# Node tiles turned by VectorE in 32x32 blocks, in place of TensorE transposes, with y kept in four PSUM banks

### Which function is being tuned?

```python
edge_feat = concatenate([x[src], x[dst], edge_attr], -1)
h = mish(edge_feat @ W1 + b1)
messages = mish(h @ W2 + b2)
agg = segment_sum(messages, dst, num_segments=10000)
u = mish(concatenate([x, agg], -1) @ W3 + b3)   # the node stage starts here
y = x + (u @ W4 + b4)
r = (y - mean(y)) * rsqrt(var(y) + 1e-5) * gamma + beta
return layernorm(x + r)
```

### What does the change do?

The upper half of W3 and each tile of x are loaded with the feature blocks of 128 on groups of 32 partitions, in four transfers each. VectorE turns such a tile in one instruction, 32x32 block by block, into `x_turned`, which has the features on partitions in the order that W3's rows now have. ScalarE and VectorE split it from there. y stays in PSUM, in four banks in turn, where VectorE wrote it to `y_row` in SBUF before. The waits follow.

```diff
@@ places and banks
-    x_row = place("x_row", [P, RING, H], F32, at_ea_all)
+    x_block = place("x_block", [P, RING, KC, P], F32, at_ea_all)
+    x_turned = [place(f"x_turned{i}", [P, KC, P], F32, at_) for i, at_ in enumerate((at_w1e, at_w1e + H * 4, at_eat, at_ea))]
...
-        if isinstance(a, int) and a + k in (0, 1):
-            return BLOCK + 2 + a + k
-        if isinstance(a, int) and a + k >= SUMMED:
-            return (ROWS + 1, ROWS, TURN, TURN + 1, BLOCK + 2, BLOCK + 3)[a + k - SUMMED]
-        return ROWS + k % 2
+        if isinstance(a, int) and a + k >= NT - 3:
+            return (BLOCK + 2, BLOCK + 3, BLOCK)[a + k - NT + 3]
+        return (TURN, TURN + 1, ROWS, ROWS + 1)[k % 4]
@@ loads (SyncE)
-                sp.dma_start(x_row[0:nodes(a, k), k % RING, :], x[rows_of(a, k), :]).then_inc(x_in[k % RING], 16)
+                m, rows = nodes(a, k), rows_of(a, k)
+                for jj in range(KC):
+                    cols = slice(jj * P, (jj + 1) * P)
+                    if m == P:
+                        sp.dma_start(x_block[jj * SQ:(jj + 1) * SQ, k % RING, :, :],
+                                     x[rows, cols].rearrange("(i b) e -> b i e", b=SQ)).then_inc(x_in[k % RING], 16)
+                    else:
+                        sp.dma_start(x_block[jj * SQ:jj * SQ + m, k % RING, 0, :], x[rows, cols]).then_inc(x_in[k % RING], 16)
@@ TensorE: every call of turn_x goes, and
-            def turn_x(a, b, k):
-                pe.wait_ge(x_in[k % RING], 16 * (b * (UNROLL // RING) + k // RING + 1))
...
-                for c in range(KC):
-                    t = pe.transpose(ps[:, TURN + k % 2, c * P:(c + 1) * P],
-                                     x_row[:, k % RING, c * P:(c + 1) * P], ident)
-                t.then_inc(turned_node, 1)
...
-                elif isinstance(a, int) and a + k >= SUMMED + 2:
-                    pe.wait_ge(xt_split, NT)
-                elif past(a + k - 3):
-                    pe.wait_ge(y_ready, a + k - 1)
+                elif past(a + k - 3) and not (isinstance(a, int) and a + k >= NT - 3):
+                    pe.wait_ge(w_ready, a + k - 3)
@@ ScalarE, xt_hi
-                act.activation(xt[0][:, par, :, j * P:j * P + m],
-                               ps[:, TURN + k % 2, :].rearrange("p (c n) -> p c n", n=P)[:, :, 0:m],
-                               ACT.Copy).then_inc(xt_hi_ready, 1)
+                act.activation(xt[0][:, par, :, j * P:j * P + m], x_turned[k % RING][:, :, 0:m], ACT.Copy).then_inc(xt_hi_ready, 1)
@@ VectorE
+            def turn_x(a, b, k):
...
+                dve.wait_ge(x_in[k % RING], 16 * KC * (b * (UNROLL // RING) + k // RING + 1))
+                if past(a + k - RING + 1):
+                    dve.wait_ge(xt_split, a + k - RING + 1)
+                last = isinstance(a, int) and a + k == NT - 1
+                blocks = 1 if last else KC
+                dve.transpose(x_turned[k % RING][:, :, 0:blocks * SQ].rearrange("p c (i b) -> p c i b", b=SQ),
+                              x_block[:, k % RING, 0:blocks, :].rearrange("p i (c a) -> p c i a", a=SQ)).then_inc(turned_node, 1)
...
                 dve.tensor_tensor(xt[1][:, par, :, j * P:j * P + m],
-                                  ps[:, TURN + k % 2, :].rearrange("p (c n) -> p c n", n=P)[:, :, 0:m],
-                                  xt[0][:, par, :, j * P:j * P + m].bitcast(F32),
-                                  ALU.subtract).then_inc(xt_split, 1)
+                dve.tensor_tensor(xt[1][:, par, :, j * P:j * P + m], x_turned[k % RING][:, :, 0:m],
+                                  xt[0][:, par, :, j * P:j * P + m].bitcast(F32), ALU.subtract).then_inc(xt_split, 1)
...
             def residual(a, b, k):
-                y = y_row[:, k % UNROLL, :]
+                y = ps[:, o_bank(a, k), :]
...
-                dve.tensor_tensor(y, ps[:, o_bank(a, k), :], y, ALU.add).then_inc(y_ready, 1)
+                dve.tensor_tensor(y, y, y_row[:, k % UNROLL, :], ALU.add).then_inc(y_ready, 1)
@@ moments_1, norm_gamma and residual2 read y from ps in the same way; VectorE's step
                 if live(a, n - 3, NT):
                     norm_gamma(a, b, n - 3)
+                if live(a, n + 10, NT):
+                    turn_x(a, b, n + 10)
                 if live(a, n - 2, NT):
                     residual(a, b, n - 2)
```

More of the change, by code:

```diff
@@ L57, in gnn_kernel @@
     WARM = 18
+    SQ = 32
+    assert P == KC * SQ and 0 < REST <= SQ
     PT = NT + GT
@@ L126, in gnn_kernel @@
     w1 = [place(f"w1_{s}", [P, XC, H], F32R) for s in ("hi", "lo")]
+    at_w1e = at[0]
     w1e = [place(f"w1e_{s}", [P, H], F32R) for s in ("hi", "lo")]
@@ L129, in gnn_kernel @@
     ft = [place(f"ft_{s}", [P, XC, H], F32R) for s in ("hi", "lo")]
+    at_eat = at[0]
     eat = place("eat", [P, H], F32R)
@@ L407, in _ @@
             sp.wait_ge(turned_x, XC * NG)
-            sp.dma_start(w34_in[:, 0:KC, :], W3[0:H, :].rearrange("(c p) n -> p c n", p=P)).then_inc(loaded_w3a, 16)
+            for jj in range(KC):
+                sp.dma_start(w34_in[jj * SQ:(jj + 1) * SQ, 0:KC, :],
+                             W3[jj * P:(jj + 1) * P, :].rearrange("(c a) n -> a c n", a=SQ)).then_inc(loaded_w3a, 16)
             sp.dma_start(w34_in[:, KC:2 * KC, :], W4.rearrange("(c p) n -> p c n", p=P)).then_inc(loaded_w4, 16)
@@ L912, in last_group @@
                 z_tile(g - 1, 0)
-                turn_x(0, 0, 0)
-                turn_x(0, 0, 1)
                 z_tile(g - 1, 1)
                 sum_tile(g - 1, 0)
-                turn_x(0, 0, 2)
-                turn_x(0, 0, 3)
                 z_tile(g - 1, 2)
@@ L960, in last_rows @@
                     sum_tile_last(i)
-                turn_x(0, 0, 4)
-                turn_x(0, 0, 5)
                 w3_block(0, 0, 0)
-                turn_x(0, 0, 6)
-                turn_x(0, 0, 7)
                 w3_block(0, 0, 1)
@@ L995, in w3_block @@
                 else:
-                    pe.wait_ge(y_ready, k - 7)
+                    pe.wait_ge(ut_split, k - 7)
                 for c in range(KC):
@@ L1040, in step @@
                     w3_block(a, b, n + 4)
-                if live(a, n + 9, NT):
-                    turn_x(a, b, n + 9)
                 if live(a, n + 4, BLOCKS):
@@ L1056, in _ @@
             w3_block(0, 0, 4)
-            turn_x(0, 0, 8)
             w3_block(0, 0, 5)
@@ L1060, in _ @@
             turn_pre(0, 0, 5)
-            turn_x(0, 0, 9)
-            turn_x(0, 0, 10)
             w4_chunk(0, 0)
@@ L1071, in _ @@
             w4_chunk(1, 3)
-            turn_x(0, 0, 11)
             turn_pre(0, 0, 6)
@@ L1219, in last_group @@
                 xt_hi(0, 0, 3)
-                act.wait_ge(loaded_w3a, 16)
+                act.wait_ge(loaded_w3a, 16 * KC)
                 weight_hi(w3a[0][:, 0, :], w34_in[:, 0, :])
@@ L1603, in last_group @@
                 same_last_rows()
-                mish_blocks(g, 1, 3, before_last=lambda: (xt_lo(0, 0, 0), xt_lo(0, 0, 1)),
+                mish_blocks(g, 1, 3, before_last=lambda: (turn_x(0, 0, 0), turn_x(0, 0, 1), xt_lo(0, 0, 0), xt_lo(0, 0, 1)),
                             after_n=lambda b: z_lo(g - 1, 0) if b == KC - 1 else None)
                 z_lo(g - 1, 1)
+                turn_x(0, 0, 2)
+                turn_x(0, 0, 3)
                 xt_lo(0, 0, 2)
@@ L1626, in last_rows @@
                 for k in range(RING, 2 * RING):
+                    turn_x(0, 0, k)
                     xt_lo(0, 0, k)
@@ L1655, in _ @@
             M0 = NB * NG
+            def turn_x(a, b, k):
+                if isinstance(a, int) and a + k == 0:
+                    dve.wait_ge(block_done, NB * (NG - 1) + KC)
+                dve.wait_ge(x_in[k % RING], 16 * KC * (b * (UNROLL // RING) + k // RING + 1))
[5 more added lines that the diff above has]
+                              x_block[:, k % RING, 0:blocks, :].rearrange("p i (c a) -> p c i a", a=SQ)).then_inc(turned_node, 1)
             def xt_lo(a, b, k):
@@ L1659, in xt_lo @@
                 dve.wait_ge(xt_hi_ready, a + k + 1)
-                dve.tensor_tensor(xt[1][:, par, :, j * P:j * P + m],
-                                  ps[:, TURN + k % 2, :].rearrange("p (c n) -> p c n", n=P)[:, :, 0:m],
-                                  xt[0][:, par, :, j * P:j * P + m].bitcast(F32),
-                                  ALU.subtract).then_inc(xt_split, 1)
+                dve.tensor_tensor(xt[1][:, par, :, j * P:j * P + m], x_turned[k % RING][:, :, 0:m],
+                                  xt[0][:, par, :, j * P:j * P + m].bitcast(F32), ALU.subtract).then_inc(xt_split, 1)
             def block_held(a, b, k):
@@ L1686, in residual @@
             def residual(a, b, k):
-                y = y_row[:, k % UNROLL, :]
+                y = ps[:, o_bank(a, k), :]
                 dve.wait_ge(w4_done, a + k + 1)
                 dve.wait_ge(x_b4, a + k + 1)
-                dve.tensor_tensor(y, ps[:, o_bank(a, k), :], y, ALU.add).then_inc(y_ready, 1)
```

(23 more changed lines are left out.)

### What does the profiler show before the change?

One profiled execution on the slowest core, in us unless ns is written; L12 is line 12 of the kernel. 1 busy time (PEld: TensorE's weight loads), 2 busy tenths in 40 slices (PEclk: granted clock), 3 DMA queues, 4 the chain that ended last, 5 costly groups with the idle time before them and its releaser, 6 DMA issues. The chain is left out here.

```text
span 1060.8 us, 17082 instructions
## 1 busy us (share of the span) xinstructions
PE 1038.8 (98%) x5069; PEld 862.5 (81%) x5069; DVE 819.6 (77%) x1474; ACT 705.0 (66%) x1230; POOL 545.2 (51%) x722
## 2 busy tenths in 40 slices
PE   8899999999999999999999999999999999999996
PEld 7788888888888888888787788888888888888884
DVE  4786677675868585858746988889888888888887
ACT  3555464555555555554747878787878787888876
POOL 5221233232323233210153868686877787877787
PEclk9999999999999999999999999999999999999999
DMA  7799844232333233332456446454545455545422
GB/s 217 218 345 374 279 75 89 50 78 55 73 59 69 59 69 59 69 95 64 104 90 204 154 155 187 154 174 149 169 158 168 154 184 163 161 159 164 137 72 80
DMA packets 76580, 146.84 MB, mean 138 GB/s; under 512 B 9055, under 2 KB 12353, under 8 KB 76417
## 3 DMA queue, kind: packets, MB, share of 16 engines
q1 hardware_dynamic: 64382, 114.92, 33.6%
q0 software_dynamic: 12160, 31.46, 14.5%
HBM read 93.61 MB, written 52.74 MB: 138 GB/s over the span
## 5 line engine op out<-in xcount | busy, mean ns | idle before, releaser
L529 POOL DMA_INDIRECT pre_table<-agg,add_now x36 | 60.8, 1688 | 222.7 <-PE ps L760 105.8
L306 PE MATMUL ps<-w_hi,ut_hi 128*128 128x512 f32 x316 | 130.7, 414 | 0.0
L306 PE MATMUL ps<-ft_hi,w_hi 128*128 128x500 f32 x320 | 124.5, 389 | 1.1 <-DVE ft_lo L1471 1.1
L306 PE MATMUL ps<-xt_hi,w3a_hi 128*128 128x512 f32 (+1 forms) x320 | 123.8, 387 | 1.4 <-DVE xt_lo L1660 1.4
L308 PE MATMUL ps<-w_hi,ut_lo 128*128 128x512 f32 x316 | 124.2, 393 | 0.0
L307 PE MATMUL ps<-ft_lo,w_hi 128*128 128x500 f32 x320 | 124.0, 388 | 0.0
L308 PE MATMUL ps<-ft_hi,w_lo 128*128 128x500 f32 x320 | 124.0, 388 | 0.0
L308 PE MATMUL ps<-xt_hi,w3a_lo 128*128 128x512 f32 (+1 forms) x320 | 123.6, 386 | 0.0
L307 PE MATMUL ps<-w_lo,ut_hi 128*128 128x512 f32 x316 | 122.9, 389 | 0.0
L307 PE MATMUL ps<-xt_lo,w3a_hi 128*128 128x512 f32 (+1 forms) x320 | 122.9, 384 | 0.0
L599 POOL TENSOR_TENSOR x_again<-x_again,beta_row 128x512 f32<-128x512 f32 (+1 forms) x79 | 118.7, 1510 | 0.2
(11 more groups left out here) (150 smaller groups left out, 2786.4 us busy)
## 6 DMA issues: line engine op xcount, KB each, us to landing
pre_table<-b_row SPq DMA_DIRECT2D x20, 1024.0 KB, 5.5
x_row<-in_x SPq DMA_DIRECT2D x78, 256.0 KB, 4.0
x_again<-in_x SPq DMA_DIRECT2D x78, 256.0 KB, 2.8
pre_row<-pre_table SPq DMA_DIRECT2D x78, 256.0 KB, 4.2
out_rows<-o_row SPq DMA_DIRECT2D x78, 256.0 KB, 3.0
w_in<-in_L_gnn_W SPq DMA_DIRECT2D x5, 1024.0 KB, 7.8
dst_row<-dst_rows SPq DMA_DIRECT2D x9, 244.1 KB
ea_all<-in_edge_attr SPq DMA_DIRECT2D x1, 1125.0 KB
```

What stands on the lines that cost most here:

```text
L306: pe.matmul(out_, lhs[0], rhs[0], start=first, stop=False)
L529: pool.indirect_dma_start(out=pre, out_offset=bass.IndirectOffsetOnAxis(ap=add_now[:, j:j + 1], axis=0), in_=agg[:, j, :], in_offset=None, ...
```

### How long did it take before?

| what | value |
|---|---|
| median of three runs (lowest, highest) | 1062.79 us (1060.23, 1062.86) |
| the profiled execution's own time, its span | 1062.57 us, 1060.8 us |
| TensorE matmul (PE) busy | 1038.8 us, 98% |
| VectorE (DVE) busy | 819.6 us, 77% |
| ScalarE (ACT) busy | 705.0 us, 66% |
| GpSimd (POOL) busy | 545.2 us, 51% |
| transposes of x on TensorE, first and last start | 506.7 us, 1005.2 us |
| DMA, mean over the span | 138 GB/s |

### Did it help?

Change in run time: -1.8%.

| | before | after |
|---|---|---|
| median, us (lowest to highest) | 1061.59 (1060.23 to 1062.86) | 1042.15 (1041.93 to 1042.43) |
| span of the profiled execution, us | 1060.8 | 1040.4 |
| TensorE matmul busy, us | 1038.8 | 1007.7 |
| VectorE busy, us | 819.6 | 840.4 |
| GpSimd busy, us | 545.2 | 515.5 |

The ratio is 0.9817, with a 95% interval from 0.98 to 0.9834: 19.4 us less. Removed from TensorE were 79 x 0.44 = 35 us, so the question is where the other 15 us went.

The account below looks back on a forecast made before the run. TensorE was taken to bound the kernel: removing 79 x 0.44 = 35 us gives 1028 us if other engines keep up. With VectorE stretching in part, about 27 us were expected, giving 1036 us, range 1025 to 1056.

Parts of the forecast that it names:

- the 27 us forecast as the net gain: Whole kernel: steady-stage steps near 6.05 us plus TensorE's full gain in the dozen tiles turned before, about 27 us in all.
- the steady stage: Node stage once running: a step near 6.05 us, from 6.37, expecting part of a VectorE stretch of up to 0.4 us.
- the saving from y in PSUM: VectorE's second residual, node stage: 0.747 us with y in PSUM against 1.128 with both inputs in SBUF, 0.38 less.
- its balance: Node-stage step: VectorE at 5.63 + 0.69 - 0.38 = 5.94 us, almost exactly TensorE's new step of 5.93.
- The full gain of TensorE in the dozen tiles turned before: Tiles turned ahead of the steady stage: each was to save TensorE's whole 0.44 us of transposes.
- The contention that was feared for the steady stage: VectorE's low part of x, now reading two SBUF inputs, might add up to 0.4 us, making the step 6.3 us.
- the four-piece loads: Loads of x in four pieces of 512-byte rows: prefetch distance and an idle queue should hide them.
- The other side: Slower outcome: VectorE stretches by 0.4 us, its waits stay, step near 6.5 us, kernel about 1070 us; slower: chance 0.09.
- the 0.7 us: VectorE's waits for GpSimd and ScalarE in each node-stage step before the change, some 0.7 us, assumed to stay in the slower outcome.

### Why the prediction came out right, and which of its steps were wrong

The prediction said 1036 us, 1025 to 1056; the kernel took 1042.15, faster as forecast. The main cause is the one it named: TensorE sets the step of the node stage, and with the transposes of x off it the step went from 6.37 to 5.92 us. With four unread transposes per tile put back on TensorE the changed kernel took 1076.18 us, 34.0 more, against 79 x 0.44 = 35 reckoned from the trace of before. But the 27 us forecast as the net gain were 19.4. Two steps behind the 27 were wrong, and in opposite directions: the steady stage was forecast too slow, and the handover from the edge stage to it too fast. That the time still came within about 6 us of the forecast was in part luck.

**The steady stage was forecast too slow.** The prediction let VectorE stretch there, because the low part of x would read two SBUF inputs, and put the step at 6.05 us. It was 5.92, TensorE's own step, with TensorE busy 400.00 of 400 us. The low part took 0.652 us, no longer than before, because GpSimd's two long additions of each step ran on either side of it. The timelines of GpSimd and VectorE in one step of the changed kernel:

```profile
799.67 1.29 POOL L611 TENSOR_TENSOR x_again<-x_again,beta_row 128x512 f32<-128x512 f32 x1
802.12 0.46 POOL L620 TENSOR_SCALAR var<-mean_var 128x1 f32<-128x1 f32 x1 [1.16 <-DVE mean_var L1698]
802.66 1.30 POOL L605 TENSOR_TENSOR y_row<-x_again,b_row 128x512 f32<-128x512 f32 x1
```

```profile
801.78 0.17 DVE L1698 BATCH_NORM_AGGREGATE mean_var<-moments 128x2 f32<-128x6 f32 x1
801.88 0.66 DVE L1658 TENSOR_TENSOR xt_lo<-x_turned,xt_hi 128x512 fp32r<-128x512 f32 x1
```

The order of the lists accounts for it: VectorE issues the mean of y just before the low part, and GpSimd waits for that mean before its next addition (1.16 us in this step, 77.6 us in 68 steps). Only a one-column instruction of GpSimd overlaps the low part, and it is this one that grew, from 0.192 us on average before the change to 0.448; GpSimd has time for it. No run changed this order, so this part of the account is read from the trace alone. Also, the saving from y in PSUM was sized at 0.38 us a tile, from a short stretch near the end; over 400 us of the steady stage the second residual went from 1.259 to 0.742 us, 0.52 less.

**That saving is what makes the change pay.** With the turns on VectorE but y in SBUF again, the kernel took 1070.58 us, 8.8 slower than the kernel before timed beside it (1061.83): the second residual took 1.201 us, VectorE was busy 392.23 of 400 us, and TensorE waited for it. The prediction had this condition, but its balance was too tight: it put 5.94 us of VectorE work against 5.93 on TensorE, where 5.68 against 5.92 was measured.

**"The full gain of TensorE in the dozen tiles turned before" the steady stage failed.** There the change lost time. From the last edge group to the thirteenth block of the node stage the kernel before took 111.8 us, and the kernel after 121.2, with 7.9 us less work on TensorE; the idle time of TensorE in that stretch grew from 2.5 to 13.8 us, and at a lower clock the work that was left took 6.0 us longer. The prediction looked only at TensorE's slots and did not ask which engine had to deliver the first tiles. In the handover VectorE turns a tile, waits 0.70 us for ScalarE's high part, makes the low part, and only then turns the next. The contention that was feared for the steady stage appeared here: GpSimd runs its first additions back to back, and one low part of x took 8.12 us in place of 0.65. With GpSimd held until the first eight tiles were split, the same operation took 0.69 us and the kernel 1037.37, 4.8 us less than the changed kernel.

The clock is the other part of the loss. TensorE stood still for 3.62 us waiting for ScalarE's copy of agg; ScalarE had waited 1.99 us for VectorE's first turns, which its list needs ahead of that copy. Behind this wait TensorE's matmuls ran at 1.2 GHz, half of full speed, as the granted clock in this row of the kernel after shows (stretch, its us, TensorE's busy time first; the clock is the third figure from the end):

```profile
513.00:518.00 5.00, 4.89 (x12) 3.84 (x13) 4.69 (x8) 2.71 (x5) 1.58 (x1) 0.50 0.66 134
```

The granted clock was 0.50 again from 566 to 568 and from 598 to 600 us, behind waits of TensorE for the table's rows and for low parts of x. With GpSimd held back these two falls were gone, and of the 7.1 us by which the handover became shorter in that trace, 4.0 came with the clock.

**The loads of x.** The prediction expected the four-piece loads to hide. No wait of TensorE or VectorE for them is in the trace of the kernel after. TensorE's waits for the table's rows, which SyncE loads as well, went from 0.8 to 2.1 us; whether the loads of x are behind that was not tested.

**The other side.** The slower outcome that the prediction named was a VectorE step of 6.5 us, with a stretched low part of x and some 0.7 us a step of waits for GpSimd and ScalarE left as they were. It did not come, and the reading behind the 0.7 us was wrong: in the steady stretch before, VectorE waited 23.0 us for GpSimd, 22.9 for TensorE and for ScalarE not at all, and after the change no wait for GpSimd was left there. The run with y in SBUF again, at 1070.58 us, shows that such a time was near, but by another term: the low part took 0.654 us there too, while the second residual took 0.46 us more, 1.201 against 0.742, and the product with gamma 0.10 more, 0.850 against 0.750.

**What stays open.** A kernel with as many transposes on TensorE as before and the change's other costs was 14.4 us slower than the kernel before. In the traces 10.7 us of that lie in the handover. GpSimd's additions at the start are a part of it: holding them back brought 4.8 us in the kernel without these transposes. Taking the first two splits of x behind the copy of agg as well gave 1036.12 us, not to be told apart from the 1037.37 without it. With both edits TensorE still waited 9.1 us in the handover, where it waited 2.3 in the kernel before: 3.5 for low parts of u, 2.1 for one of x, 1.9 for agg and 1.6 for the table's rows. These were not taken apart further.

### What carries over to other kernels?

When work leaves the engine that sets the step, reckon a whole step of the engine that takes it in, with what the change takes off that engine; here 0.70 us went on and 0.52 came off, and without the second the change loses. Then look at the handover into the stage separately: there the new producer has no lead, and one late operation cost the idle time, and in this kernel a lower clock behind it. An operation with two SBUF inputs on VectorE should not meet a run of GpSimd additions; here one wait on a semaphore was worth 4.8 us.

### What was not expected of the hardware?

- A VectorE subtraction of 128x512 with both inputs in SBUF was held for 8.12 us, through five GpSimd additions in a row and not only one, though its record starts before the first; with GpSimd held back it took 0.69 us.
- VectorE's turn of a 128x512 float32 tile in 32x32 blocks took 0.697 us, about what an addition or subtraction of that size takes there (0.652 to 0.699), from a tile whose four feature blocks lie on four groups of 32 partitions.
